# A four-layer macaron kernel: in the linear-attention ("flow") stage, products are put in another order at its first chunk, its last chunk and inside its running sums

## The diff under test

Five things move; no product or elementwise operation of the computation is added or removed.

1. In both running sums PE issues the two `last_row` products (`carried`) first and the two `until` products (`running`) after them. The second sum waits for `w2` only between the two pairs, the first sum for its second sigmoid only before the second `carried`.
2. In step i = 0 PE does the projections of chunk 1 ahead of the second sum of chunk 0, and the first sum of chunk 1 right behind it. ACT takes chunk 1's sigmoids and values ahead of the exponential table. Two `keep_busy` calls of 8 and 3 products there become one of 2.
3. In step i = 7 (the last chunk's second and third sum) DVE does the reciprocal, `comp` and `f` ahead of `turn(6, 2)` instead of behind it; PE gets a `keep_busy(8, 1)` behind `states(6, 3)`.
4. In step i = 8 DVE does the `variances` first, then the four turns of chunk 7, and `leave(6)` only behind them. The last projection goes to bank 1 instead of bank 0, as bank 0 is still being read. A `keep_busy` of 6 is gone, another of 6 becomes 4.
5. `LATE[6]` is 2 instead of 1: chunks 6 and 7 go into the second group of the statistics.

```diff
-        LATE = {1: 1, 2: 2, 3: 2, 4: 2, 5: 1, 6: 1}
+        LATE = {1: 1, 2: 2, 3: 2, 4: 2, 5: 1, 6: 2}
...
+                    if i == 0:
+                        gates(a)
+                        value_copy(a)
                     if now:
                         act.preload_act_table_set("natural_log_exp_and_others")
                         act.wait_ge(S.pr2, b + 1)
...
+                    if b == NCH:
+                        variances(number + 1, False)
                     if 0 <= c:
                         turn(c, 0)
                         turn(c, 1)
-                    if 1 <= c:
+                    if 1 <= c < NCH - 1:
                         leave(c - 1)
-                    if b == NCH:
-                        variances(number + 1, False)
...
-                    if 0 <= c:
+                    if 0 <= c and b != NCH - 1:
                         turn(c, 2)
...
+                    if b == NCH - 1:
+                        turn(c, 2)
                     if now and b:
                         dve.wait_ge(S.bd, b)
...
+                leave(NCH - 2)
                 leave(NCH - 1)
...
+                def second_sum(b):
+
+                    after(pe, S.snap2, b)
+                    after(pe, S.qqT, b)
+                    after(pe, S.oT, b - 1)
+                    if b == 0:
+                        pe.wait_ge(S.init, 2)
                     for m in range(2):
-                        add(bank[to + m], until[:, :], x[:, (1 - m) * CH:(2 - m) * CH], True, False)
-                        last = add(bank[to + m], last_row[:, :], carry[:, m * CH:(m + 1) * CH], False, True)
-                    return last
+                        carried(3, m, fl.cum2)
+                    pe.wait_ge(S.w2, b + 1)
+                    for m in range(2):
+                        last = running(3, m, fl.w2)
+                    last.then_inc(S.c2, 1)
...
-                    add(bank[0], ones3[:, :], bias_rows[:, 2, :], True, False)
+                    to = bank[1 if c == NCH - 1 else 0]
+                    add(to, ones3[:, :], bias_rows[:, 2, :], True, False)
...
                     if i == 0:
-                        keep_busy(8, 5)
+                        keep_busy(2, 5)
+                        queries_keys(a)
+                        values(a)
                     if now:
-                        pe.wait_ge(S.w2, b + 1)
...
+                        second_sum(b)
+                    if i == 0:
+                        first_sum(a)
...
-                    if i == NCH:
-                        keep_busy(6, 1)
...
                     if now:
+                        if i == NCH - 1:
+                            keep_busy(8, 1)
                         pe.wait_ge(S.qq, b + 1)
...
-                keep_busy(6, 1)
+                keep_busy(4, 2)
                 turned_output(NCH - 1)
                 project(NCH - 1)
```

More of the change, by code:

```diff
@@ L1064, in flow @@
                             .then_inc(S.cs, 1)
-                    if a < NCH:
-                        act.wait_ge(S.qkp, a + 1)
-                        after(act, S.qq, a - 1)
-                        qk = fl.qk[:, a % 2, :].rearrange("p (s b c) -> p b s c", s=2, c=P)
-                        for m in range(2):
-                            A(qk[:, 2 * m:2 * m + 2, :, :], bank[1 + m].rearrange("p (b s c) -> p b s c", b=2, c=P),
-                              ACT.Sigmoid).then_inc(S.sig, 1)
+                    if a < NCH and i != 0:
+                        gates(a)
                     if now:
@@ L1075, in flow @@
                             .then_inc(S.sa, 1)
-                    if a < NCH:
-                        act.wait_ge(S.vp, a + 1)
-                        after(act, S.kv, TILES * (a - 2))
-                        after(act, S.bd, a - 2)
-                        A(fl.v[:, a % 3, :], bank[0], ACT.Copy).then_inc(S.v, 1)
+                    if a < NCH and i != 0:
+                        value_copy(a)
                     if now:
@@ L1448, in leave @@
                     dve.wait_ge(S.out, c + 1)
-                    add_to_x(c, first, bank[0], 1.0, S.x, number)
+                    add_to_x(c, first, bank[1 if c == NCH - 1 else 0], 1.0, S.x, number)
                     wait_apart(dve, S.x, c + 1)
@@ L1774, in states, with carried @@
                             .then_inc(S.s, 1)
[L1776 to L1781 removed]
+                def carried(to, m, carry):
+                    add(bank[to + m], last_row[:, :], carry[:, m * CH:(m + 1) * CH], True, False)
@@ new lines, in running @@
+                def running(to, m, x):
+                    return add(bank[to + m], until[:, :], x[:, (1 - m) * CH:(2 - m) * CH], False, True)
+                def second_sum(b):
[4 more added lines that the diff above has]
+                        pe.wait_ge(S.init, 2)
+                    for m in range(2):
+                        carried(3, m, fl.cum2)
+                    pe.wait_ge(S.w2, b + 1)
+                    for m in range(2):
+                        last = running(3, m, fl.w2)
+                    last.then_inc(S.c2, 1)
@@ new lines, in first_sum, with queries_keys @@
+                def first_sum(a):
+                    if a == 0:
+                        pe.wait_ge(S.init, 2)
+                    pe.wait_ge(S.sig, 2 * a + 1)
+                    carried(1, 0, fl.cum1)
+                    pe.wait_ge(S.sig, 2 * a + 2)
+                    carried(1, 1, fl.cum1)
+                    for m in range(2):
+                        last = running(1, m, fl.qk[:, a % 2, :])
+                    last.then_inc(S.c1, 1)
+                def queries_keys(a):
+                    pe.wait_ge(S.xT, a + 1)
+                    for m in range(2):
+                        add(bank[1 + m], ones3[:, :], bias_rows[:, 0, :], True, False)
+                        for n in range(2):
+                            last = add(bank[1 + m][:, 2 * P * n:2 * P * (n + 1)], fl.xT[:, tile(2 * m + n)],
+                                       fw[:, 0:2, :].rearrange("p a b -> p (a b)"), False, n == 1)
+                    last.then_inc(S.qkp, 1)
@@ L1783, in turned_output, with values @@
+                def values(a):
+                    after(pe, S.x, a - 2)
+                    add(bank[0], ones3[:, :], bias_rows[:, 1, :], True, False)
+                    for t in range(TILES):
+                        last = add(bank[0][:, tile(t)], fl.xT[:, tile(t)], fw[:, 2, :], False, t == TILES - 1)
+                    last.then_inc(S.vp, 1)
                 def turned_output(c):
```

45 lines of the change are left out of this document (18 added, 27 removed).

## The program it belongs to

```python
q = sigmoid(x @ Wq + bq);  k = sigmoid(x @ Wk + bk);  v = x @ Wv + bv
sink_incoming   = 1 / sum_d((q + EPS) * (cumsum(k) + EPS)) * normal      # "first sum"
source_outgoing = 1 / sum_d((k + EPS) * (cumsum(q) + EPS)) * normal
conserved_sink   = sum_d((q + EPS) * (cumsum(k * source_outgoing) + EPS)) / normal   # "second sum"
conserved_source = sum_d((k + EPS) * (cumsum(q * sink_incoming) + EPS)) / normal
cs = exp(conserved_source)
source_competition = cs / cumsum(cs) * normal                            # "third sum"
out = causal_dot_product(q * (sink_incoming / normal), k, v * source_competition) * sigmoid(conserved_sink)
return out @ Wo + bo
```

## Baseline

| what | before |
|---|---|
| time, median of 3 runs | 952.87 us (952.53 to 953.35) |
| the profiled execution | 950.32 us, span of its instructions 948.6 us |
| busy share of the span | PE 92%, DVE 76%, ACT 67%, POOL 62% |
| mean granted clock of PE | 0.976 of full speed |
| flow stage | about 511 to 719.5 us of the span |

### One profiled run, no edit

One profiled execution on the slowest core, in us unless ns is written; L12 is line 12 of the kernel. 1 busy time (PEld: TensorE's weight loads), 2 busy tenths in 40 slices (PEclk: granted clock), 3 DMA queues, 4 the chain that ended last, 5 costly groups with the idle time before them and its releaser, 6 DMA issues.

```text
span 948.6 us, 14332 instructions
## 1 busy us (share of the span) xinstructions
PE 869.5 (92%) x3991; PEld 464.8 (49%) x3991; DVE 718.6 (76%) x1541; ACT 637.2 (67%) x1153; POOL 588.4 (62%) x560
## 2 busy tenths in 40 slices
PE   7989897777987999999999799999977899999998
PEld 6845463344543444444444456555534344444443
DVE  6956669985676788888864588887875888888874
ACT  3078789977866888788785444444314888788884
POOL 2065775668567766666676455554446766666774
PEclk9999979889999999999999999999989999999999
DMA  8000000000002222221120000000002221233330
GB/s 226 12 1 1 0 1 1 0 1 1 1 1 89 90 91 91 89 88 40 51 89 0 1 1 0 1 1 1 0 1 88 92 86 55 64 97 100 101 101 23
DMA packets 27407, 42.12 MB, mean 44 GB/s; under 512 B 5320, under 2 KB 19036, under 8 KB 27356
## 3 DMA queue, kind: packets, MB, share of 16 engines
q1 hardware_dynamic: 27356, 41.52, 13.7%
HBM read 39.15 MB, written 2.36 MB: 44 GB/s over the span
## 4 chain that ended last, share of the span: by engine, by line
PE 40%; DVE 21%; issue 18%; POOL 10%; ACT 9%; DMA 1%; DVEq 1%; SPq 1%; POOLq 0%; ACTq 0%
PE bank L1511 9%; PE bank L1513 9%; PE bank L1512 9%; POOL arena L823 5%; DVE arena L1356 3%; ACT bank L1016 3%; PE bank L1766 3%; ACT arena L1008 1%; POOL rstd L718 1%; PE bank L1733 1%; DVE arena L1403 1%; DVE arena L1402 1%; PE bank L1606 1%; DVE stats L1188 1%; PE bank L1773 1%
## 5 line engine op out<-in xcount | busy, mean ns | idle before, releaser
L805 POOL TENSOR_TENSOR arena<-arena 128x512 f16<-128x512 f32 x256 | 293.0, 1158 | 127.2 <-ACT arena L1008 126.4
L1356 DVE TENSOR_TENSOR arena<-bank,arena 128x512 f32<-128x512 f32 x256 | 172.9, 687 | 76.1 <-ACT bank L1016 59.1
L1008 ACT ACTIVATE arena<-arena 128x512 f16<-128x512 f32 x256 | 160.6, 627 | 77.5 <-DVE arena L1356 76.1
L1016 ACT ACTIVATE bank<-bank,eb 128x512 f32<-128x512 f32 x256 | 166.1, 653 | 8.5 <-PE bank L1513 8.0
L1511 PE MATMUL bank<-arena,ew1hi 128*128 128x512 f16 x256 | 97.5, 381 | 2.0 <-DVE arena L1356 2.0
L1512 PE MATMUL bank<-arena,ew1hi 128*128 128x512 f16 x256 | 97.4, 380 | 0.0
L1513 PE MATMUL bank<-arena,ew2lo 128*128 128x512 f16 x256 | 97.3, 380 | 0.0
L1511 PE MATMUL bank<-arena,ew2hi 128*128 128x512 f16 x256 | 97.3, 380 | 0.0
L1512 PE MATMUL bank<-arena,ew2hi 128*128 128x512 f16 x256 | 97.3, 380 | 0.0
L1513 PE MATMUL bank<-arena,ew1lo 128*128 128x512 f16 x256 | 97.3, 380 | 0.0
L830 POOL TENSOR_TENSOR arena<-arena 128x512 f32<-128x512 f32 (+1 forms) x24 | 32.6, 1374 | 90.1 <-DVE arena L1474 65.5
(11 more groups left out here) (278 smaller groups left out, 1877.6 us busy)
## 6 DMA issues: line engine op xcount, KB each, us to landing
arena<-wrows SPq DMA_DIRECT2D x64, 512.0 KB, 5.6
X<-in_L_attn_x_dram SPq DMA_DIRECT2D x8, 256.0 KB, 4.2
out_dram<-X SPq DMA_DIRECT2D x8, 256.0 KB, 5.5
arena<-in_L_ffn_ew_dram SPq DMA_DIRECT2D x2, 512.0 KB, 6.6
arena<-in_L_ffn_ew_dram SPq DMA_DIRECT2D x1, 1024.0 KB
wrows<-arena SPq DMA_DIRECT2D x16, 16.0 KB
arena<-in_L_ffn_gens_dram SPq DMA_DIRECT2D x1, 192.0 KB, 2.4
arena<-in_L_ffn_w_gate_dram SPq DMA_DIRECT2D x1, 192.0 KB, 3.0
```

Of the source, the lines that this page charges most:

```text
L805: pool.tensor_tensor(mo.hlo[:, u % 8, :], mo.hw[:, u % 4, :], mo.hhi[:, u % 8, :], ALU.subtract).then_inc(S.hlo, 1)
L1008: A(mo.hhi[:, u % 8, :], mo.hw[:, u % 4, :], ACT.Copy).then_inc(S.hhi, 1)
L1016: A(bank[MM1_BANK[u]][:, :], bank[MM1_BANK[u]][:, :], ACT.Gelu, scale=1.0 / WS, bias=eb1[:, u:u + 1]).then_inc(S.gelu, 1)
L1356: TT(mo.hw[:, u % 4, :], bank[MM1_BANK[u]][:, :], mo.wB[:, p, u // EB, :], ALU.mult)\
```

## Timing with the edit

Change in run time: -0.41%.

| | before | after |
|---|---|---|
| median | 951.46 us (947.1 to 953.35, 10 runs) | 947.45 us (944.07 to 949.98, 10 runs) |
| the profiled execution | 950.32 us, span 948.6 | 946.31 us, span 944.6 |
| mean granted clock of PE | 0.976 | 0.973 |

The ratio is 0.9959, with a 95% interval from 0.9944 to 0.9974: 3.9 us faster, between 2.5 and 5.3. The forecast was 5.2 faster. The sum comes close by luck, as two of its three terms don't: the middle, which was put at nothing, gave 1.1, and the end, put at 4.2, gave 2.5; the two misses cancel for the most part. That the forecast of 947.7 for the median lies so near to 947.45 is luck too: it was counted from 952.87, and over ten runs the kernel before came out 1.4 lower.

The account below looks back on a forecast made before the run. PE was taken to bound the six middle steps, leaving waits at the two ends to gain from. Start -1.0 and end -4.2 gave -5.2 us: 945.1 from the profiled 950.32, or 947.7 as median; range 944.7 to 950.8.

Parts of the forecast that it names:

- the middle: Six middle steps of the flow stage: PE is the bound at full clock, so the new order changes nothing, 0 us.
- the end: Steps i = 7 and 8: earlier reciprocal, turns following PE, less a clock fall; -4.2 us, from -5.7 to -2.5.
- the forecast of 947.7 for the median: Whole program: 945.1 us against the profiled execution, plus 2.55 because the runs shown had a median of 952.87.
- The start: Step i = 0: 2.0 us saved by chunk 1's earlier work, 1.0 lost to a clock fall; -1.0, from -2.0 to 0.
- A long spell: Step i = 0: a half-clock spell as long as the one before, behind PE's new 3.1 us gap, loses 2.0 us.
- The statistics, about 1.1, now lie ahead of `turn(7, 0)`, which is not late for it: Step i = 8 on DVE: about 1.1 us of statistics cost nothing, as PE is busy with `turned_output(6)` until 699.8.
- 1.5 lost: Step i = 7: the clock falls ahead of `states(6, 3)`, which ends `states(7, 0)` at 699.5 instead of 698.0.
- the prediction's own signs: End: last third sum to experts' transposes 4 to 6 us below 29.7; wrong if half clock exceeds some 6 us.
- The first: Clock holds in one or both new gaps, at start and end: -6.2 to -7.7 us, 945.2 to 946.7; chance 0.28.
- the second: A third clock fall, ahead of the last output, or a longer spell: +2 to +3 us, 948.5 to 950.7; chance 0.20.
- The third: Slow spells only move ahead: start 0, end -2.5, taken back by a fall at the last output; 951 to 952.8; chance 0.10.
- the last rival: Step i = 7: the 8 fillers run at half clock and delay PE; +1.9 us, 954.8; chance 0.06.

Follow-up runs that it names:

- the one with swapped weights: The kernel before with only the third sum's two small products swapped, `last_row` first and `until` second: 949.54 us (one run), six middle steps 22.87 us each.

## Looking back

### Why the prediction was right or wrong

**The start: right in its chain, lucky in its size.** -1.0 was forecast and -1.3 measured; 0.95 of it lies behind chunk 1's transposes, the stretch that the working covered, and 0.34 ahead of them, mostly chunk 0's first sum, which no longer waits for its second sigmoid (it starts 0.89 behind the last group of the projections instead of 1.13) and was not counted. The working had 2.0 without a fall of the clock and 1.0 for the fall. With 14 fillers in the gap the stretch takes 24.60 against 26.58 before (549.98 - 523.40): 2.0, and the fall costs 1.03. That the spell was as short as I took it was luck: of the six profiles with this gap unfilled four have the short spell and two the long one of 6.8 us, and behind a long one the stretch takes 26.8, 0.2 longer than before. A long spell was put at 2.0 and costs 2.2, so the bound of 0 is too low by that. That POOL becomes the chain and that the table load costs nothing is in the rows.

**The middle: wrong.** The step that failed is "I cost its new order there at nothing, on both sides". PE was the bound, but it did wait for the second sigmoid, under the tail of the product before, and that cost 0.18 us a step. The reason given for the bound ("PE stands still 2 us in 137, so waits have no more than that to give") fails with it: those 2 us are still there, 1.98 before and after, and the 1.1 came out of time that the profile shows as busy. That 1.1 is less than 2 is chance. The run with the old order and the one with swapped weights show the cause.

**The end: the mechanism right, its size off, -4.2 against -2.5.** Two steps failed.

"The statistics, about 1.1, now lie ahead of `turn(7, 0)`, which is not late for it" failed: they took 4.0 (695.92 to 699.94), as POOL's products ran beside them. I had their cost from rows where POOL was idle, and moved them into the stretch where the same working puts POOL's four outer products. The Trainium skill, "SBUF — State Buffer", section "SBUF: two separate sides", speaks of this: VectorE and GpSimd share a pair of ports, and an operation of VectorE with two inputs in SBUF (against one of GpSimd that reads SBUF), or in a mode that uses both ports, takes it as an exclusive lock for the whole instruction, as GpSimd's does. The trace agrees: the held operations end 0.07 and 0.08 behind the end of a product on POOL, while turns, whose products take one input from a bank, keep their 1.28 us beside the same products.

The fall of the clock in step 7 came where it was forecast, but its price, "1.5 lost", was too small: the spell lasted 6.8 us, as long as the one before, and not some 3 as at the start. It held both `states(6, 3)` and the first half of the fillers, which were put behind the wait instead of into it. Without spell and without held statistics the end takes 26.51, 6.3 less than before, where the working had 5.7.

How the missing 1.7 divides between the two has no answer, as either limit alone keeps the end at 30 us or more. With the statistics held, a spell as short as at the start (the run with only the end) or a clock that holds in step 7 (the moved fillers) gives 30.28 or more; with the statistics out of the way, the long spell and the fillers behind it give 30.08.

By the prediction's own signs the end went wrong: from the last third sum to the experts' transposes it takes 714.84 - 687.65 = 27.19, only 2.5 less than 29.7 and not 4 to 6, and the clock stood at 0.50 for 6.8 us, more than "some 6 us". The other signs of the end came as listed: chunk 7's turns have no `leave` between them, and `leave(6)`, at 709.90, is over before the last projection.

**The rivals.** The first, a clock that holds in both new gaps, was made by the run with the fillers moved. It did not give 6.2 to 7.7: the stage takes 204.39, 4.3 less than before, as the statistics held the turns and the clock fell behind them. Only with the statistics moved too does it come, and then it goes beyond the rival's 945.2 to 946.7, to 941.0. Of the second, the longer spell came, in step 7, and the third fall did not (1.00 in 708 to 710); its 948.5 should read 949.7 by its own "+2". The third had the spell of old length in step 7 and "-2.5" for the end, and that was measured, but its start did gain in this execution and no fall at the last output took anything back. The fillers as a loss, the last rival, did not come: the spell ended behind the fourth or fifth of them, and without them the time is the same.

### What to carry to other kernels

Before a small VectorE operation is moved, see what GpSimd runs at its new place: an operation costed at 0.2 us can take 2 there, several in a row. An engine that is nearly all busy can still wait in every step; compare the end of the releaser with the start of the waiting instruction, not the idle column. And when two limits end within a few tenths of a microsecond of each other, a cure for one shows nothing or even a loss (-0.2 and +1.6 here) until both are cured (-3.8).

### What the runs showed of the hardware

- DVE's small operations were held by POOL's outer products for up to one whole product each (1.98 against 0.19 us), and four in a row in the run with the turn first, among them a TENSOR_SCALAR with one input (1.85 against 0.18). POOL's own four products took 7.66 or 7.67 with held operations beside them.
- The clock's spells at 0.50 behind these gaps lasted about 3.4 us or about 6.8. Behind the same gap of 3.23 us in step 0 four executions had the short and two the long one; they cost 1.0 and 2.2 there (24.60 without, 25.63 and 26.8 with). Fillers inside both gaps kept it at 1.00 there (the runs with the fillers moved); the same eight behind the gap did not.
- PE's wait for the second sigmoid, 0.14 us a step by the starts, left no idle time in its column, as the group ahead of it was still shown as busy: the middle's idle time is 1.98 us with the wait and without it.
